# The tail of a one-core ViT layer: who mixes which output tile, and in how many batches the tiles leave

## The chip, the core and the metric

The kernel runs on one core of one Trainium2 chip. A core has a matrix engine (TensorE, PE in the profile, with its weight loads as PEld), a vector engine (VectorE, DVE), a scalar engine (ScalarE, ACT), a general engine (GpSimd, POOL) and a queue engine that issues transfers (SyncE, SP). They run on their own and meet at semaphores. The metric is the device time of one execution in microseconds (us), lower is better.

## What is computed

A patch embedding, an attention with a sigmoid in place of the softmax, a layer norm, a mixture of experts with two of eight experts for each token and one shared expert, and a last layer norm:

```python
h = _L0_tok_ref(x, W, b)                       # 32 images x 36 tokens, width 256
h = _layernorm(h + _L0_attn_ref(h, ...))
# mixture of experts on xf = h, E = 8, K = 2, hidden width 352
scores = softmax(xf @ gate_w.T); _, idx = top_k(scores + gate_b, K)
y = sum over the two chosen e of scores[e] * (silu((xf @ w1[e] + b1[e]) * (xf @ w3[e] + b3[e])) @ w2[e] + b2[e])
z = silu((xf @ sw1 + sb1) * (xf @ sw3 + sb3)) @ sw2 + sb2
out = _layernorm(h + (y + z))
```

(The sum over chosen experts is written in the reference as a product with a mostly zero weight matrix; the lines above are shortened.)

## The kernel before, in words

There are 1152 tokens, nine tiles (`NT`) of 128 tokens by 256 columns of float32. After attention and the first layer norm each tile stands in `resid`. The routed experts work on `R` = 25 row tiles: POOL gathers token rows from DRAM, PE multiplies (`up`, `down`), DVE and ACT gate, and POOL scatters each result tile to `y_rows` in DRAM (`scatter`). The shared expert is cut in nine units (three groups of three tiles, three chunks of the hidden width); eight units are done before the routed loop, the last after it (`shared_up(UNITS - 1)`, line 1225).

What follows the routed loop is the tail, and the change lies in it.

- The shared expert's down product of a tile (`shared_down`, line 1247, three products with K of 128, 128 and 97 rows) goes to a PSUM bank (`y_bank`), and DVE adds `resid` and keeps it in `acc` (`keep_shared`, line 907; `acc` is a view of the buffer that the profile calls hT_acc). For tiles 0 to 5 this is done before and at the start of the routed loop, for tiles 6, 7 and 8 after it.
- SP loads the routed results back, two rows for each token, one transfer of 256 KB for each tile (`yg`, a view of gath; line 423), once all scatters have landed.
- The two routed results are weighted and added to `acc`. There are two ways. A tile in `MIXED` (0, 3 and 6) is mixed by DVE: two scalar_tensor_tensor (`combine`, line 1024), each multiplying a row by its weight and adding. A tile in `SUMMED` (the six others) is summed by PE in a PSUM bank (`sum_of`): an opening product with the identity brings `acc` into the bank (`begin_sum`, line 1359), and two closing products with diagonal matrices of the weights (`diag`, made by ACT, line 675) add the routed rows (`end_sum`, line 1364).
- DVE takes mean and variance of each tile in the order 0 to 8 (`moments2`, lines 1031 and 1033).
- The tiles leave in `BATCHES` (0 to 2, 3 to 6, 7 and 8). For each batch POOL computes the variance plus epsilon (line 524) and its power -0.5 (rstd, line 527). For all but the last it also makes the negated product with the mean (nmr, lines 533 and 536), ACT normalises (line 696), and SP stores the batch to `out` (line 427) when its semaphore is full. The last batch is normalised by DVE itself (`finish`, line 1038).

The order of each engine's work is the order in which the code writes it. `y_ready` is one semaphore that counts the shared and the routed evictions together, so the three late shared tiles are counted behind the 25 routed ones (`shared_place`).

Of the kernel before, what the change touches and what calls it, by code (L numbers as in the profile page):

```python
# [18 lines left out]
def vit_layer(nc, wp_T, small, w1, b1, w3, b3, w2, b2, sw1, sw3, sw2, sb2, out):  # L19
# [33 lines left out]
    MIXED = range(0, NT, NT // DT)  # L53
    SUMMED = [t for t in range(NT) if t not in MIXED]
    BATCHES = [(0, 3), (3, NT - 2), (NT - 2, NT)]
# [13 lines left out]
    with ExitStack() as ctx:  # L69
# [30 lines left out]
        diag = sb("diag", [P, NT - DT, TOP, P])  # L100
# [219 lines left out]
        def shared_place(t):  # L320
            return t if t < SF else t + R

# [27 lines left out]
        def y_bank(t):  # L350

            return ps_hi[:, 0 if t in (1, 3, SF, SF + 2) else 3, 0:D]
# [5 lines left out]
        def sum_of(t):  # L358

            if t not in SUMMED:  # L360
                return acc[:, t, :]
            banks = [ps_hi[:, 2], ps_lo[:, 0], ps_lo[:, 1], ps_hi[:, 1], ps_lo[:, 2], ps_lo[:, 3]]
            return banks[SUMMED.index(t)][:, 0:D]
# [69 lines left out]
        def _(pool):  # L433
# [88 lines left out]
            for i, (a, b) in enumerate(BATCHES):  # L522
# [7 lines left out]
                if b == NT:  # L530
                    continue
# [9 lines left out]
        def _(act):  # L541
# [151 lines left out]
            for i, (a, b) in enumerate(BATCHES[:-1]):  # L693
# [7 lines left out]
        def _(dve):  # L701
# [203 lines left out]
            def keep_shared(t):  # L905
                dve.wait_ge(mm2_done, shared_place(t) + 1)
# [108 lines left out]
            for t in range(SF, NT):  # L1015
                keep_shared(t)


            def combine(t):
                dve.wait_ge(yg_loaded[t], 16)  # L1020
                dve.wait_ge(y_ready, shared_place(t) + 1)
# [23 lines left out]
            finish(len(BATCHES) - 1)  # L1045
# [3 lines left out]
        def _(pe):  # L1049
# [180 lines left out]
            def shared_down(t, chunks=range(NHC)):  # L1230
                g, x = t // GRP, t % GRP * P
                pe.wait_ge(shid_ready, NHC * g + chunks[-1] + 1)
# [8 lines left out]
                elif t == SF - 1:  # L1241
                    pe.wait_ge(y_ready, t)
                else:
                    pe.wait_ge(y_ready, t + R - 1)
                for j in chunks:
                    m = ROWS[j]
                    last = mm(y_bank(t), hsT[0:m, g % 2, j, x:x + P], w2s[0:m, j, SH * D:(SH + 1) * D],  # L1247
                              start=(j == 0), stop=(j == NHC - 1))
                if j == NHC - 1:
                    last.then_inc(mm2_done, 1)  # L1250
# [106 lines left out]
            def begin_sum(t):  # L1357
                pe.wait_ge(y_ready, shared_place(t) + 1)
                mm(sum_of(t), ident[:, :], acc[:, t, :], start=True, stop=False)  # L1359
# [15 lines left out]
            begin_sum(SUMMED[3])  # L1375
            shared_down(SF, range(NHC - 1))
            shared_down(SF + 1, range(NHC - 1))
            shared_down(SF, [NHC - 1])
            shared_down(SF + 1, [NHC - 1])
            shared_down(SF + 2)  # L1380
            pe.wait_ge(sgated_ready, UNITS)
            for t in SUMMED[4:]:
                begin_sum(t)
# [38 lines left out]
```

## Time and profile before

| | us |
|---|---|
| median of 3 runs (lowest, highest) | 233.29 (232.93, 233.44) |
| the profiled execution | 233.04 |
| its span, first to last instruction | 231.2 |
| PE busy in the span | 214.1 (93%) |
| DVE, ACT, POOL busy | 123.6, 93.3, 69.9 |
| mean granted TensorE clock | 0.988 of full speed |

The span's last 20 us look different from the rest: PE is busy until 221.7 us and idle after, and the slices of the transfer engines are full at 213 to 219 (the loads of the routed results) and again behind 227 (the last two stores). All times in the text are us from the span's start, or durations in us.

A timeline row gives the start, the length, the engine, the line, the operation, output and inputs, and the count of records; in brackets the idle time before it and what ended it. PE has two records for each float32 product. Lines of helper functions are those of the helper.

### The profile page before, as it was taken

To read this page: it belongs to the slowest core of one execution; us is meant where nothing else is said; L and a number is where in the kernel's file an instruction comes from. 1 tells how busy PE (TensorE), PEld (TensorE's weight loads), DVE (VectorE), ACT (ScalarE), POOL (GpSimd) and SP (SyncE) were. 2 spreads that over 40 slices of the span, in tenths; PEclk is the share of its full clock that TensorE was granted. 3 is DMA by queue.
4 is the path that set the end of the run, shared out by engine and by line. 5 is a ranking of instruction groups with operands and counts; after the bars stand their busy time and mean duration, and the time that the engine had idled before them with its cause. 6 is when DMAs were issued, how large, how long until landed. Compare 5 with 4: busy or idle time off the path is not lost.

```text
span 231.2 us, 5452 instructions
## 1 busy us (share of the span) xinstructions
PE 214.1 (93%) x1784; PEld 160.6 (69%) x1785; DVE 123.6 (53%) x359; ACT 93.3 (40%) x209; POOL 69.9 (30%) x110
## 2 busy tenths in 40 slices
PE   7999999898999989999999999999999999999930
PEld 7989866665765547766777777777777777786620
DVE  2979357474549798525535435345354353432761
ACT  5863575555651622216544323333243243311041
POOL 7600111121111001231454445535544453231250
PEclk9999999999999999999999999999999999999995
DMA  6999655454468920110122121221221212115824
GB/s 223 352 370 327 197 154 164 130 144 115 143 195 235 347 97 0 48 47 23 48 69 68 56 80 45 67 69 45 68 68 55 82 45 45 45 45 135 298 69 138
DMA packets 20086, 28.63 MB, mean 124 GB/s; under 512 B 1986, under 2 KB 16547, under 8 KB 20067
## 3 DMA queue, kind: packets, MB, share of 16 engines
q1 hardware_dynamic: 17668, 21.82, 29.7%
q0 software_dynamic: 2400, 6.56, 9.4%
q8 instruction: 12, 0.20, 0.3%
q14 instruction: 6, 0.05, 0.1%
HBM read 22.74 MB, written 5.64 MB: 123 GB/s over the span
## 4 chain that ended last, share of the span: by engine, by line
PE 48%; DVE 3%; ACT 1%; POOL 1%; issue 1%; ACTq 0%
PE ps_lo L1177 24%; PE ps_hi L1199 14%; PE ps_hi L1186 3%; PE ps_hi L1164 2%; PE ps_hi L1247 2%; PE ps_lo L1225 1%; DVE hT_acc L1024 1%; DVE stats L1031 1%; PE ps_lo L1359 1%; ACT hT_acc L696 1%; POOL rstd L527 0%; PE ps_lo L1364 0%; DVE hT_acc L907 0%; PE ps_hi L1359 0%; PE ps_hi L1364 0%
## 5 line engine op out<-in xcount | busy, mean ns | idle before, releaser
L1177 PE MATMUL ps_lo<-w,xT 128*128 x200 | 63.2, 459 | 0.3 <-ACT xT L647 0.3
L875 DVE TENSOR_TENSOR work<-ps_lo,scratch 128x352 f32<-128x352 f32 x50 | 23.9, 519 | 51.0 <-PE ps_lo L1177 51.0
L1177 PEld LDWEIGHTS ps_lo<-w,xT 128*128 128x128 f32 x200 | 37.7, 189 | 18.0 <-issue 0.6
L498 POOL DMA_INDIRECT gath<-h_rows,idx x25 | 24.4, 976 | 63.6 <-PE ps_hi L1164 41.6
L1199 PE MATMUL ps_hi<-w2s,hidT 128*128 x150 | 36.4, 379 | 0.0
L506 POOL DMA_INDIRECT y_rows<-yb,dest x25 | 24.7, 986 | 26.1 <-DVE yb L890 26.1
L1199 PEld LDWEIGHTS ps_hi<-w2s,hidT 128*128 128x128 f32 x150 | 26.7, 191 | 2.7
L647 ACT ACTIVATE xT<-ps_hi 128x256 f32<-128x256 f32 x25 | 9.5, 382 | 46.2 <-PE ps_hi L1164 46.2
L1225 PE MATMUL ps_lo<-h1T,w 128*128 128x384 f32 (+1 forms) x72 | 25.6, 495 | 1.1 <-DVE work L901 1.1
L559 ACT ACTIVATE scratch<-ps_lo 36x576 f32<-36x576 f32 x32 | 20.6, 644 | 14.2 <-PE ps_lo L1101 13.8
L653 ACT ACTIVATE work<-work 128x352 f32<-128x352 f32 x25 | 12.4, 497 | 19.2 <-DVE work L883 19.2
L1225 PEld LDWEIGHTS ps_lo<-h1T,w 128*128 128x128 f32 (+1 forms) x72 | 12.3, 181 | 9.5 <-issue 3.0
L883 DVE TENSOR_TENSOR work<-work 128x352 f32<-128x352 f32 x25 | 13.1, 525 | 3.3 <-DVE work L875 1.9
L890 DVE COPY yb<-ps_hi 128x256 f32<-128x256 f32 x25 | 10.6, 425 | 7.0 <-PE ps_hi L1199 7.0
L1247 PE MATMUL ps_hi<-w2s,gath 128*128 128x256 f32 (+1 forms) x54 | 12.9, 383 | 0.6 <-DVE hT_acc L907 0.6
L771 DVE TENSOR_TENSOR scratch<-ps_hi,small_t 128x128 f32<-128x128 f32 x32 | 7.7, 281 | 9.1 <-PE ps_hi L1111 9.1
L478 POOL TENSOR_TENSOR var_eps<-mv,eps 128x1 f32<-128x1 f32 x9 | 1.8, 200 | 35.5 <-DVE mv L789 35.5
L1186 PE MATMUL ps_hi<-ident,work 128*128 128x128 f32 (+1 forms) x75 | 12.3, 272 | 0.0
L611 ACT ACTIVATE work<-ps_lo,small_t 128x384 f32<-128x384 f32 (+1 forms) x9 | 5.2, 578 | 16.9 <-PE ps_lo L1225 16.8
L1247 PEld LDWEIGHTS ps_hi<-w2s,gath 128*128 128x128 f32 (+1 forms) x54 | 10.0, 190 | 2.9 <-issue 1.3
L1126 PE MATMUL ps_hi<-scratch 128*32 128x72 f32 x512 | 11.3, 229 | 0.4 <-issue 0.3
L1164 PEld LDWEIGHTS ps_hi<-ident,gath 128*128 128x128 f32 x50 | 7.0, 140 | 6.2 <-issue 3.6
(172 smaller groups left out, 328.6 us busy)
## 6 DMA issues: line engine op xcount, KB each, us to landing
w<-in_w SPq DMA_DIRECT2D x16, 352.0 KB
scratch<-in_b SPq DMA_DIRECT2D x2, 1408.0 KB, 9.1
gath<-y_rows SPq DMA_DIRECT2D x9, 256.0 KB, 5.0
w2s<-in_w SPq DMA_DIRECT2D x8, 256.0 KB
gath<-in_wp_T SPq DMA_DIRECT2D x2, 864.0 KB, 8.0
gath<-in_wp_T SPq DMA_DIRECT2D x6, 272.0 KB, 3.8
h_rows<-resid SPq DMA_DIRECT2D x9, 128.0 KB, 2.2
gath<-in_wp_T SPq DMA_DIRECT2D x6, 144.0 KB, 4.3
```

What stands on the lines that cost most here:

```text
L498: nc.gpsimd.indirect_dma_start(out=xg[:, r % 2, :], out_offset=None, in_=h1_dram, in_offset=bass.IndirectOffsetOnAxis(ap=idx[:, r:r + 1], ...
L506: nc.gpsimd.indirect_dma_start(out=y_dram, out_offset=bass.IndirectOffsetOnAxis(ap=dest[:, r:r + 1], axis=0), in_=yb[:, r % 2, :], in_offs ...
L559: nc.scalar.activation(att[u][keys, :, queries].rearrange("k (p x) q -> k p x q", p=PAIRS), ps_lo[keys, PAIRS * u:PAIRS * (u + 1), 0:C * H ...
L653: nc.scalar.activation(hid[:, u, :], gated[:, u, :], ACT.Silu).then_inc(hid_ready, 1)
L875: v.tensor_tensor(dst, ps_lo[:, u * 2 + i, 0:HID], b13[:, bass.ds(e * H2 + i * HID, HID)], ALU.add).then_inc(done, 1)
L883: v.tensor_tensor(gated[:, u, :], up1, up3, ALU.mult).then_inc(gated_ready, 1)
L1164: last = nc.tensor.transpose(ps_hi[:, 0, c * P:(c + 1) * P], xg[:, u, c * P:(c + 1) * P], ident[:, :])
L1177: last = mm(ps_lo[:, u * 2 + i, 0:HID], xT[:, u, c * P:(c + 1) * P], w13[:, c, bass.ds(e * H2 + i * HID, HID)], start=(c == 0), stop=(c == ...
L1186: last = nc.tensor.transpose(ps_hi[0:m, 1, j * P:(j + 1) * P], hid[:, u, s:s + m], ident[:, :])
L1199: last = mm(routed_y_bank(r), hidT[0:m, u, j, :], w2s[0:m, j, bass.ds(e * D, D)], start=(j == 0), stop=(j == NHC - 1))
L1225: last = mm(ps_lo[0:rows, 2 * u + j, 0:GT], w13[:, c, at:at + rows], h1T[:, c, g * GT:(g + 1) * GT], start=(c == 0), stop=(c == C - 1))
L1247: last = mm(y_bank(t), hsT[0:m, g % 2, j, x:x + P], w2s[0:m, j, SH * D:(SH + 1) * D], start=(j == 0), stop=(j == NHC - 1))
```

## The change

Four edits, all in the tail.

- `MIXED` becomes (0, 1, 3, 5) and `SUMMED` 2, 4, 6, 7, 8: DVE mixes four tiles, PE sums five. There is one pair of diagonals less.
- The shared down products of tiles 6, 7 and 8 no longer go to a bank of their own and over DVE's `keep_shared`. Their sums are opened with `resid`, and the shared products are added in the same bank (`add_shared`). The three `keep_shared` go.
- `BATCHES` becomes 0 to 2, 3 to 5, 6 and 7, and 8. ACT normalises the first two batches, DVE the last two; POOL computes rstd for four batches, and there are four stores.
- `shared_place` falls away, since all waits on `y_ready` for a shared tile now are for tiles 0 to 5.

```diff
-    MIXED = range(0, NT, NT // DT)
+    MIXED = (0, 1, 3, 5)
-    BATCHES = [(0, 3), (3, NT - 2), (NT - 2, NT)]
+    BATCHES = [(0, 3), (3, 6), (6, NT - 1), (NT - 1, NT)]
...
-            return ps_hi[:, 0 if t in (1, 3, SF, SF + 2) else 3, 0:D]
+            return ps_hi[:, 0 if t in (1, 3) else 3, 0:D]
...
-            banks = [ps_hi[:, 2], ps_lo[:, 0], ps_lo[:, 1], ps_hi[:, 1], ps_lo[:, 2], ps_lo[:, 3]]
+            banks = [ps_hi[:, 2], ps_lo[:, 0], ps_lo[:, 1], ps_hi[:, 1], ps_hi[:, 0]]
...
-                if b == NT:
+                if a >= 6:
                     continue
...
-            for i, (a, b) in enumerate(BATCHES[:-1]):
+            for i, (a, b) in enumerate(BATCHES[:2]):
...
-            for t in range(SF, NT):
-                keep_shared(t)
...
-            finish(len(BATCHES) - 1)
+            finish(2)
+            finish(3)
...
+            def add_shared(t, chunks):
+                pe.wait_ge(shid_ready, NHC * (t // GRP) + chunks[-1] + 1)
+                for j in chunks:
+                    x = t % GRP * P
+                    mm(sum_of(t), hsT[0:ROWS[j], t // GRP % 2, j, x:x + P], w2s[0:ROWS[j], j, SH * D:(SH + 1) * D],
+                       start=False, stop=False)
...
             def begin_sum(t):
-                pe.wait_ge(y_ready, shared_place(t) + 1)
-                mm(sum_of(t), ident[:, :], acc[:, t, :], start=True, stop=False)
+                if t < SF:
+                    pe.wait_ge(y_ready, t + 1)
+                mm(sum_of(t), ident[:, :], acc[:, t, :] if t < SF else resid[:, t, :], start=True, stop=False)
...
-            begin_sum(SUMMED[3])
-            shared_down(SF, range(NHC - 1))
-            shared_down(SF + 1, range(NHC - 1))
-            shared_down(SF, [NHC - 1])
-            shared_down(SF + 1, [NHC - 1])
-            shared_down(SF + 2)
-            pe.wait_ge(sgated_ready, UNITS)
-            for t in SUMMED[4:]:
-                begin_sum(t)
+            begin_sum(SF + 1)
+            pe.wait_ge(y_ready, SF + R - 1)
+            begin_sum(SF + 2)
+            for t in range(SF, NT):
+                add_shared(t, range(NHC - 1))
+            for t in range(SF, NT):
+                add_shared(t, [NHC - 1])
             for t in SUMMED:
                 end_sum(t)
```

PE's order from the last shared up product to the first closing product, before. L1247 are the shared down products, L1359 the openings, L1364 the closings; the number behind yg_loaded is the tile.

```order
L1359 MATMUL ps_hi<-hT_acc,ident 128x256 [waits y_ready]
L1247 MATMUL ps_hi<-w2s,gath 128x256 [waits y_ready,shid_ready]
L1247 MATMUL ps_hi<-w2s,gath 128x256
L1247 MATMUL ps_hi<-w2s,gath 128x256 [waits y_ready,shid_ready]
L1247 MATMUL ps_hi<-w2s,gath 128x256
L1247 MATMUL ps_hi<-w2s,gath 128x256 [waits y_ready,shid_ready] x3
L1247 MATMUL ps_hi<-w2s,gath 128x256 x2
L1359 MATMUL ps_lo<-hT_acc,ident 128x256 [waits y_ready,sgated_ready]
L1359 MATMUL ps_lo<-hT_acc,ident 128x256 [waits y_ready]
L1364 MATMUL ps_hi<-gath,diag 128x256 [waits yg_loaded1]
```

The same place in the changed kernel, where L1248 is `add_shared`:

```order
L1359 MATMUL ps_hi<-resid,ident 128x256
L1359 MATMUL ps_hi<-resid,ident 128x256 [waits y_ready]
L1248 MATMUL ps_lo<-w2s,gath 128x256 [waits shid_ready]
L1248 MATMUL ps_lo<-w2s,gath 128x256
L1248 MATMUL ps_hi<-w2s,gath 128x256 [waits shid_ready]
L1248 MATMUL ps_hi<-w2s,gath 128x256
L1248 MATMUL ps_hi<-w2s,gath 128x256 [waits shid_ready]
L1248 MATMUL ps_hi<-w2s,gath 128x256
L1248 MATMUL ps_lo<-w2s,gath 128x256 [waits shid_ready]
L1248 MATMUL ps_hi<-w2s,gath 128x256 [waits shid_ready] x2
L1364 MATMUL ps_hi<-gath,diag 128x256 [waits yg_loaded2]
```

The waits for DVE's evictions (y_ready) between the shared products are gone, as are the two openings behind them; the one y_ready left is for a routed eviction. The first closing product is tile 2's instead of tile 1's.

DVE's order from tile 4's statistics to tile 8's, before. L1024 is `combine`, L1031 and L1033 are `moments2`.

```order
L1031 BN_STATS stats2<-ps_lo 128x6 [waits sum_done]
L1033 BN_AGGR mv2<-stats2 128x2 [waits stats2_ready]
L1031 BN_STATS stats2<-ps_hi 128x6 [waits sum_done]
L1033 BN_AGGR mv2<-stats2 128x2 [waits stats2_ready]
L1024 SCALAR_TENSOR_TENSOR hT_acc<-gath,rw,hT_acc 128x256 [waits rw_ready,y_ready,yg_loaded6]
L1024 SCALAR_TENSOR_TENSOR hT_acc<-gath,rw,hT_acc 128x256 [waits mix0_ready]
L1031 BN_STATS stats2<-hT_acc 128x6 [waits mix_ready]
L1033 BN_AGGR mv2<-stats2 128x2 [waits stats2_ready]
L1031 BN_STATS stats2<-ps_lo 128x6 [waits sum_done]
L1033 BN_AGGR mv2<-stats2 128x2 [waits stats2_ready]
L1031 BN_STATS stats2<-ps_lo 128x6 [waits sum_done]
L1033 BN_AGGR mv2<-stats2 128x2 [waits stats2_ready]
```

And in the changed kernel, from tile 4's statistics to tile 8's (L1019, L1026 and L1028 are the same operations):

```order
L1026 BN_STATS stats2<-ps_lo 128x6 [waits sum_done]
L1028 BN_AGGR mv2<-stats2 128x2 [waits stats2_ready]
L1019 SCALAR_TENSOR_TENSOR hT_acc<-gath,rw,hT_acc 128x256 [waits rw_ready,y_ready,yg_loaded5]
L1019 SCALAR_TENSOR_TENSOR hT_acc<-gath,rw,hT_acc 128x256 [waits mix0_ready]
L1026 BN_STATS stats2<-hT_acc 128x6 [waits mix_ready]
L1028 BN_AGGR mv2<-stats2 128x2 [waits stats2_ready]
L1026 BN_STATS stats2<-ps_lo 128x6 [waits sum_done]
L1028 BN_AGGR mv2<-stats2 128x2 [waits stats2_ready]
L1026 BN_STATS stats2<-ps_hi 128x6 [waits sum_done]
L1028 BN_AGGR mv2<-stats2 128x2 [waits stats2_ready]
L1026 BN_STATS stats2<-ps_hi 128x6 [waits sum_done]
L1028 BN_AGGR mv2<-stats2 128x2 [waits stats2_ready]
```

The mixed tile of this stretch is now tile 5 and stands ahead of three summed tiles, where tile 6 was mixed behind a summed tile 5.

## Rows read from the trace of the kernel before

**Rows 1.** Chain of waits, 205 to 232: start, length, engine, output, line.

```profile
224.47 0.60 ACT hT_acc L696
...
225.53 0.94 ACT hT_acc L696 x2
```

**Rows 2.** DVE's timeline, 203 to 232: start, length, line, operation.

```profile
217.59 0.43 DVE L1031 BATCH_NORM_STATS2 stats<-ps_lo 128x6 f32<-128x256 f32 x1 [0.21 <-PE ps_lo L1364]
...
218.16 1.00 DVE L1024 SCALAR_TENSOR_TENSOR hT_acc<-gath,rw,hT_acc 128x256 f32<-128x256 f32 x2
...
219.76 0.40 DVE L1031 BATCH_NORM_STATS2 stats<-ps_lo 128x6 f32<-128x256 f32 x1
...
220.84 1.01 DVE L1024 SCALAR_TENSOR_TENSOR hT_acc<-gath,rw,hT_acc 128x256 f32<-128x256 f32 x2
...
222.34 0.18 DVE L1033 BATCH_NORM_AGGREGATE mv<-stats 128x2 f32<-128x6 f32 x1
...
225.40 0.99 DVE L1038 TENSOR_SCALAR hT_acc<-ps_lo,mv,rstd 128x256 f32<-128x256 f32 x2 [1.81 <-POOL rstd L527]
```

**Rows 3.** POOL's timeline, 203 to 232; last row: nine rstd of one column.

```profile
218.32 0.37 POOL L524 TENSOR_TENSOR var_eps<-mv,eps 128x3 f32<-128x3 f32 x1 [9.33 <-DVE mv L1033]
...
222.87 1.01 POOL L527 TENSOR_TENSOR rstd<-var_eps,half_neg 128x4 f32<-128x4 f32 x1
...
224.24 0.20 POOL L536 TENSOR_TENSOR nmr<-nmr,neg_one 128x4 f32<-128x4 f32 x1
...
224.66 0.70 POOL L527 TENSOR_TENSOR rstd<-var_eps,half_neg 128x2 f32<-128x2 f32 x1
...
L481 POOL TENSOR_TENSOR rstd<-var_eps,half_neg x9: 548/561/674, 33.5 to 69.7; 128x1 f32<-128x1 f32 x9
```

**Rows 4.** PE's timeline, 203 to 232; last row: its weight loads (PEld).

```profile
209.71 0.59 PE L1359 MATMUL ps_hi<-hT_acc,ident 128*128 128x256 f32 x2
...
213.07 1.53 PE L1247 MATMUL ps_hi<-w2s,gath 128*128 128x256 f32 x6 [0.18 <-DVE hT_acc L907]
...
217.73 1.13 PE L1364 MATMUL ps_lo<-gath,diag 128*128 128x256 f32 x4 [0.18 <-DMA gath<-y_rows]
...
219.68 1.99 PE L1364 MATMUL ps_lo<-gath,diag 128*128 128x256 f32 x8
...
219.67 1.59 PEld L1364 LDWEIGHTS ps_lo<-gath,diag 128*128 128x128 f32 x8 [0.35 <-DMA gath<-y_rows]
```

**Rows 5.** Loads of tiles 0 and 2: issue ns, start; us to landing.

```profile
L423 SPq DMA_DIRECT2D gath<-y_rows x1: 339/339/339, 210.5 to 210.5; - x1
...
DMA to landing us min/median/max: 2.6/2.6/2.6
...
L423 SPq DMA_DIRECT2D gath<-y_rows x1: 432/432/432, 211.3 to 211.3; - x1
...
DMA to landing us min/median/max: 5.0/5.0/5.0
```

**Rows 6.** The three output stores: issue ns, first and last start; us to landing.

```profile
L427 SPq DMA_DIRECT2D out<-hT_acc x3: 389/389/509, 222.0 to 226.9; - x3
...
DMA to landing us min/median/max: 2.5/3.0/3.8
```

**Rows 7.** Busy us by stretch: PE, PEld, DVE, ACT, POOL, PEclk, DMA, GB/s.

```profile
223.20:224.20 1.00, 0.00 (x0) 0.00 (x0) 0.35 (x2) 0.00 (x0) 0.89 (x2) 1.00 0.93 317
...
227.40:229.60 2.20, 0.00 (x0) 0.00 (x0) 0.00 (x0) 0.00 (x0) 0.00 (x0) 0.50 1.00 338
...
213.30:215.10 1.80, 1.74 (x8) 1.18 (x7) 0.51 (x3) 0.00 (x0) 0.00 (x0) 1.00 0.88 205
215.10:219.00 3.90, 3.70 (x16) 2.90 (x17) 3.42 (x10) 0.00 (x0) 0.59 (x2) 1.00 0.94 347
```

**Rows 8.** PE's timeline, 0 to 14.

```profile
6.67 0.45 PE L1062 MATMUL ps_hi<-first_lo,first_hi 128*128 128x288 f32 x1
...
9.11 0.29 PE L1062 MATMUL ps_hi<-first_hi 128*128 128x288 f32 x1
```

More of the change, by code:

```diff
@@ L99, in vit_layer @@
         yb = sb("yb", [P, 2, D])
-        diag = sb("diag", [P, NT - DT, TOP, P])
+        diag = sb("diag", [P, NT - len(MIXED), TOP, P])
         ident = sb("ident", [P, P])
@@ L318, in vit_layer @@
         UNITS = NT // GRP * NHC
-        def shared_place(t):
-            return t if t < SF else t + R
         LOOP0 = 4
@@ L905, in keep_shared @@
             def keep_shared(t):
-                dve.wait_ge(mm2_done, shared_place(t) + 1)
+                dve.wait_ge(mm2_done, t + 1)
                 v.tensor_tensor(acc[:, t, :], y_bank(t), resid[:, t, :], ALU.add).then_inc(y_ready, 1)
@@ L1014, in _ @@
             shared_gate(UNITS - 1)
-            for t in range(SF, NT):
-                keep_shared(t)
             def combine(t):
                 dve.wait_ge(yg_loaded[t], 16)
-                dve.wait_ge(y_ready, shared_place(t) + 1)
+                dve.wait_ge(y_ready, t + 1)
                 dve.wait_ge(rw_ready, 1)
@@ L1228, in shared_up, with shared_down @@
                         last.then_inc(sup_done, 1)
-            def shared_down(t, chunks=range(NHC)):
+            def shared_down(t):
                 g, x = t // GRP, t % GRP * P
-                pe.wait_ge(shid_ready, NHC * g + chunks[-1] + 1)
+                pe.wait_ge(shid_ready, NHC * (g + 1))
                 if t == 0:
@@ L1242, in shared_down @@
                     pe.wait_ge(y_ready, t)
[L1243 to L1246, printed above, removed]
+                for j, m in enumerate(ROWS):
                     last = mm(y_bank(t), hsT[0:m, g % 2, j, x:x + P], w2s[0:m, j, SH * D:(SH + 1) * D],
                               start=(j == 0), stop=(j == NHC - 1))
-                if j == NHC - 1:
-                    last.then_inc(mm2_done, 1)
+                last.then_inc(mm2_done, 1)
+            def add_shared(t, chunks):
[4 more added lines that the diff above has]
+                       start=False, stop=False)
             base = ps_hi[:, 2, :]
```

## The prediction

> **What bounds the kernel now.** I read the page first, then the chain of waits for the last 26 us, then the timelines of DVE, POOL, ACT and PE there, the landings of the transfers, and busy time by stretch. Up to 210 us PE is the engine that decides, and nothing of the change lies on its path there. The end is another matter: the chain goes over DVE's statistics of tile 6, POOL's four small operations, four ACT normalisations up to 226.47 [rows 1 to 3], and then the output stores. Four facts of this stretch carry the argument.
>
> First, DVE is full from 217.6 on: a tile that it mixes itself costs 1.60 (218.16 to 219.76), a tile summed by PE costs 0.54 (219.76 to 220.84 for two) [rows 2]. Second, the routed results come back slowly. Tile 2's load is issued at 211.3 and lands 5.0 later, at 216.3; PE's sum of tile 4 begins on its landing at 217.73 and that of tile 7 at 219.67, so a tile lands every 0.65: tile 3 at 217.1, tile 5 at 218.4, tile 6 at 219.0, tile 8 at 220.3 [rows 4, 5]. Third, POOL works its chain one batch after the other: the middle batch's rstd starts at 222.87, its last product ends at 224.44, only then does the last batch's variance come, and its rstd runs from 224.66 to 225.36 though DVE had the statistics at 223.6 (DVE is released by it at 225.40) [rows 2, 3]. Fourth, the last two stores (768 KiB) go out at 226.5 and 226.9, their data flows from 227.4 at 338 GB/s, and the last lands 3.8 after its issue, at 230.7; the span ends 0.5 later at 231.2 [rows 6, 7].
>
> **The change part by part.**
>
> PE. Three openings of a sum with a finished tile and nine shared products with three evictions between them become two openings with the residual and the same nine products, now straight into the sum. Three products took 1.53 with their start-up, so 0.51 each at most; eleven from 209.71 on end at 215.3 at the latest [rows 4]. Before, the last three products only ended at 214.6, with one eviction and two openings still to come. Whatever PE gains there is worth nothing: the first closing product of the new order is tile 2's, and that waits for the landing at 216.3. It takes 1.13 as tile 4's did after its landing [rows 4], so tile 2's statistics begin at 216.3 + 1.13 + 0.03 = 217.5, against 217.59 before [rows 2]: 0.1 gained. The closings of 4, 6, 7 and 8 follow on their landings and end by 222, each before DVE asks.
>
> DVE. The three evictions go, and tile 1 is mixed instead of summed. Tile 0's data is there at 213.1 (issue 210.5, landing 2.6) [rows 5], so tiles 0 and 1 take 3.2 of a stretch that is 4.4 long before 217.5: hidden, with 1.2 to spare. From 217.5: tile 2 0.54 (its aggregate starting 0.03 sooner than that sum, which I neglect), tile 3 1.60, tile 4 0.54, then tile 5's aggregate starts 1.50 after its first product, as tile 6's did (220.84 to 222.34) [rows 2]. That is 217.5 + 0.57 + 1.60 + 0.54 + 1.50 = 221.7. Before, the middle batch ended with tile 6's aggregate at 222.34: 0.64 earlier, 0.54 of it because the batch has two mixed tiles and one summed where it had two and two. Tiles 6 to 8 (three summed) end at 223.4, against 223.6.
>
> POOL. The middle batch has three columns. The rstd operation takes 0.56 for one column (median of nine), 0.70 for two and 1.01 for four [rows 3], so 0.86 for three, 0.15 less. It ends its chain at 224.44 - 0.64 - 0.15 = 223.65. The batch of tiles 6 and 7 then has variance and rstd as the last batch had: end 224.57 (before 225.36). The added batch of tile 8 costs one variance and one rstd more, about 0.2 + 0.08 + 0.56 = 0.85, ending at 225.4. That is hidden by DVE's two normalisations of tiles 6 and 7, which run 224.6 to 225.6 (0.99 for two [rows 2]); tile 8 follows to 226.1. Before, DVE ended at 226.39.
>
> ACT. Three normalisations instead of four save 0.47 more (0.94 for two): 226.47 - 0.64 - 0.15 - 0.47 = 225.2 [rows 1]. Two fewer diagonals early on save nothing, PE does not wait for them.
>
> SP. The middle store (384 KiB instead of 512) is issued at 225.2, the store of tiles 6 and 7 when DVE has them at 225.65, the added one of tile 8 at 226.1. Data flows 0.9 after the first issue (226.5 to 227.4 before [rows 6, 7]), from 226.1; each later one is in the queue before the one ahead has drained, so 786 KB at 338 GB/s take 2.33 without a gap: 228.45, against 229.75. What follows the bulk is not known for the new sizes. The last store before trailed it by 0.95; the first store (384 KiB, 2.5 from issue to landing) by 2.5 - 0.9 - 1.16 = 0.44 [rows 6]. With 0.95 the last landing is 229.4 and the gain 1.3; with 0.44 it is 1.8. I take 0.95, the nearer row, since it too belongs to a small store behind others. A third reading goes by landings: 384 KiB land 2.5 after issue (227.7), the next 256 KiB came 1.2 after its forerunner (229.5 to 230.7), and tile 8's 128 KiB costs between 0.6 and 1.2 more: 229.5 to 230.1, a gain of 0.6 to 1.2. That is the upper end of the range.
>
> The sum against the profiled execution: 233.04 - 1.3 = 231.75. That execution lay 0.25 under the median of the runs, so the forecast of the median is 232.0.
>
> **Two places where a rule bears on it.** POOL's first operation of batch 0 took 0.37, from 218.32 to 218.69, while DVE's product of tile 3 (two tensors from SBUF) held 218.16 to 218.66; undisturbed it took 0.20 [rows 2, 3]. The Trainium skill, "SBUF — State Buffer", section "Who interferes with whom", says that a VectorE instruction with two SBUF inputs and a GpSimd instruction that reads SBUF exclude each other, whichever began first holding the port to its end; by that rule, the trace agrees. In the new order tile 5's first product would start at 220.2 while POOL's last small operation of batch 0 runs about 220.18 to 220.38. By the rule DVE waits 0.2 there and the sum is 232.2; by the rows, which show no DVE delay, it is 232.0.
>
> The last two stores' data followed one another without a gap at 338 GB/s [rows 7]. The same page, section "The DMA setup-cost knee", states about 2 us fixed for each transfer and advises the largest single one, which speaks against cutting the tail in two. Paid beside the data it changes nothing; an estimate from that page with the fixed part paid once more behind the data is 228.1 + 2.3 = 230.4 for the last landing, and 232.95 for the time.
>
> **The rivals.**
> - A shorter trail (gain 1.8): 231.5. For it: the first store's 0.44 [rows 6]. Against: that store was alone.
> - Stores pay by piece: gain 0.6 to 1.2, and 0.4 if the last is served wholly after the others (their bulk ends at 228.05; 0.9 to the first byte, 0.39 of data and 0.95 of trail make 230.3); time 232.1 to 232.9. For it: 1.2 between the last two landings where the data needs 0.78. Against: the share of 1.00 over 227.4 to 229.6 [rows 7].
> - The change does not give PE what it says: in its new pause of 1 to 1.7 us the granted clock falls to half (1.2 GHz) and each closing pair takes up to double, 1.75 for 0.87 (products of one shape are recorded at 0.45 near 6.7, soon after PE's start, and 0.29 at 9.1 [rows 8]). The sums of tiles 2 to 8 then end at 218.1, 219.8, 221.6, 223.3 and 225.1, tile 8 is normalised at 227.4, lands near 230.1, and the time is 232.7. Against: PE's last records end at 221.67 and 223.2 to 224.2 still reads 1.00 [rows 4, 7].
> - Slower: the loads slip. DVE now mixes tiles 0 and 1 from 213.1 on, in just the stretch (213.3 to 215.1) in which the loads run at 205 GB/s instead of 347 [rows 7]. If the mixing reads slow them, tile 2's landing slips, and it has no slack: each us costs one, all through DVE's queue. A slip of 1.3 eats the gain, from 1.75 the kernel is slower, at 2 it reads 234.0. The present dip costs 1.8 x (1 - 205/347) = 0.74, so it would have to be over three times as deep. Against: from 215.1 to 219.0 DVE was 88% busy, mixing too, and the loads held 347.
>
> **How the numbers follow.** Forecast as reckoned (own range 231.7 to 232.4) 0.55; shorter trail 0.14; by piece 0.18; clock 0.05; slipped loads 0.05; 0.03 for anything else. About 0.2% (0.47 us) can be told from no change. Faster therefore holds the forecast, the shorter trail, most of the by-piece case and the clock case: 0.84. Within 0.2%: the worst of the by-piece case and a slip near 1.3: 0.11. Slower: 0.05. The range 231.2 to 232.9 leaves out about 0.1 on either side.
>
> **What would show it.** Right: PE pauses before tile 2's first closing product, which starts at the landing near 216.3; tile 2's statistics at 217.5; POOL's rstd of the middle batch near 222.2 at about 0.86; the middle store issued near 225.2, the last near 226.1; last landing near 229.4. Wrong: PE closing products twice as long and PEclk under 1.00 before 222; tile 2 landing after 216.8; a mixed tile over 1.7; rstd of one column longer than 0.8; or more than 1.2 between the last two landings.

## The result: faster by 2.4 us, outside the forecast range

The changed kernel takes 230.93 us (median of 6 runs, 230.34 to 231.56), the kernel before 233.37 (6 runs, 232.93 to 233.99): ratio 0.9893, 95% interval 0.9873 to 0.9914. Forecast were 232.0 and a range of 231.2 to 232.9. Measured once more, in another session, it was 231.44 against 233.08, ratio 0.9931 (0.9915 to 0.9948). The direction was right and both measurements are clear of no change; the gain was 1.6 to 2.4 where 1.3 was forecast. The second measurement lies inside the forecast range, the first 0.3 below it.

The profiled execution took 230.86, its span 229.1. DVE's timeline of the changed kernel (start, length, engine, line, operation, tiles), which answers to [rows 2]:

```profile
213.00 1.00 DVE L1019 SCALAR_TENSOR_TENSOR hT_acc<-gath,rw,hT_acc 128x256 f32<-128x256 f32 x2 [2.01 <-DMA gath<-y_rows]
...
216.66 0.43 DVE L1026 BATCH_NORM_STATS2 stats<-ps_hi 128x6 f32<-128x256 f32 x1 [0.36 <-PE ps_hi L1364]
...
217.23 1.00 DVE L1019 SCALAR_TENSOR_TENSOR hT_acc<-gath,rw,hT_acc 128x256 f32<-128x256 f32 x2
...
219.38 1.00 DVE L1019 SCALAR_TENSOR_TENSOR hT_acc<-gath,rw,hT_acc 128x256 f32<-128x256 f32 x2
...
220.88 0.18 DVE L1028 BATCH_NORM_AGGREGATE mv<-stats 128x2 f32<-128x6 f32 x1
...
223.77 0.54 DVE L1033 TENSOR_SCALAR hT_acc<-ps_lo,mv,rstd 128x256 f32<-128x256 f32 x1 [1.12 <-POOL rstd L524]
224.24 0.98 DVE L1033 TENSOR_SCALAR hT_acc<-ps_hi,mv,rstd 128x256 f32<-128x256 f32 x2
```

POOL's, which answers to [rows 3]:

```profile
217.39 0.37 POOL L521 TENSOR_TENSOR var_eps<-mv,eps 128x3 f32<-128x3 f32 x1 [8.54 <-DVE mv L1028]
217.85 1.14 POOL L524 TENSOR_TENSOR rstd<-var_eps,half_neg 128x3 f32<-128x3 f32 x1
...
219.35 0.20 POOL L533 TENSOR_TENSOR nmr<-nmr,neg_one 128x3 f32<-128x3 f32 x1
...
221.41 0.85 POOL L524 TENSOR_TENSOR rstd<-var_eps,half_neg 128x3 f32<-128x3 f32 x1
...
222.62 0.19 POOL L533 TENSOR_TENSOR nmr<-nmr,neg_one 128x3 f32<-128x3 f32 x1
...
223.04 0.70 POOL L524 TENSOR_TENSOR rstd<-var_eps,half_neg 128x2 f32<-128x2 f32 x1
...
223.97 0.56 POOL L524 TENSOR_TENSOR rstd<-var_eps,half_neg 128x1 f32<-128x1 f32 x1
```

PE's, which answers to [rows 4]:

```profile
209.56 1.03 PE L1359 MATMUL ps_hi<-resid,ident 128*128 128x256 f32 x4
...
213.45 1.02 PE L1248 MATMUL ps_hi<-w2s,gath 97*128 97x256 f32 x4
215.49 1.13 PE L1364 MATMUL ps_hi<-gath,diag 128*128 128x256 f32 x4 [1.01 <-DMA gath<-y_rows]
...
219.18 1.89 PE L1364 MATMUL ps_hi<-gath,diag 128*128 128x256 f32 x8
```

The load of tile 2 (issue, then us from issue to landing), which answers to the second half of [rows 5], and the four stores ([rows 6]):

```profile
L420 SPq DMA_DIRECT2D gath<-y_rows x1: 432/432/432, 211.2 to 211.2; - x1
...
DMA to landing us min/median/max: 4.3/4.3/4.3
```

```profile
L424 SPq DMA_DIRECT2D out<-hT_acc x4: 344/388/489, 221.1 to 225.7; - x4
...
DMA to landing us min/median/max: 2.5/2.8/3.2
```

Busy time by stretch (PE, PEld, DVE, ACT, POOL, PEclk, DMA share, GB/s), as in [rows 7]:

```profile
213.30:215.10 1.80, 1.17 (x6) 0.69 (x4) 1.69 (x5) 0.00 (x0) 0.00 (x0) 1.00 0.93 290
215.10:219.00 3.90, 3.05 (x12) 2.07 (x13) 3.30 (x10) 0.00 (x0) 1.52 (x2) 1.00 0.87 317
...
221.00:223.00 2.00, 0.07 (x1) 0.00 (x0) 1.55 (x7) 0.28 (x2) 1.59 (x5) 1.00 0.47 159
223.00:225.00 2.00, 0.00 (x0) 0.00 (x0) 1.23 (x3) 1.39 (x3) 1.41 (x3) 0.66 0.11 37
```

The reader sees the pause of PE (1.01 before 215.49), the mixed tiles at the old 1.60 each (217.23 to 218.83 for tile 3), POOL's three-column rstd of the middle batch at 0.85, the added one-column rstd at 0.56, and DVE released at 223.77 where it was 225.40. Step by step, with the landings and issues of the third column read one by one:

| | forecast | measured | difference |
|---|---|---|---|
| tile 2 lands | 216.3 | 215.45 | -0.85 |
| its statistics begin | 217.5 | 216.66 | -0.84 |
| tile 5's aggregate begins | 221.7 | 220.88 | -0.82 |
| POOL's chain of the middle batch ends | 223.65 | 222.81 | -0.84 |
| DVE ends | 226.1 | 225.22 | -0.88 |
| middle store issued | 225.2 | 224.41 | -0.79 |
| last landing | 229.4 | 228.7 | -0.7 |

The miss sits at the head of the chain: every later step is off by about the same 0.8 (0.70 to 0.88). The chain of waits of the changed kernel passes through it:

```profile
211.17 4.28 DMA gath<-y_rows
...
215.49 1.15 PE ps_hi L1364 x4
...
216.66 0.44 DVE stats L1026
```

Tile 2's load took 4.3 from its issue where it had taken 5.0, and the whole tail began 0.14 sooner (its issue at 211.17 against 211.31). In [rows 7] the loads ran at 205 GB/s between 213.3 and 215.1; here at 290.

### The profile page after: what moved, and what is told of

The parts are those of the page before. It is cut to its first block, busy times and chain, and to the rows that moved or that the text cites. A ratio compares the mean times of both kernels' runs of the same rounds, so it can differ in the third digit from the quotient of the medians.

```text
span 229.1 us, 5435 instructions
## 1 busy us (share of the span) xinstructions
PE 212.2 (93%) x1778; PEld 159.1 (69%) x1779; DVE 123.8 (54%) x359; ACT 92.3 (40%) x206; POOL 70.5 (31%) x112
## 4 chain that ended last, share of the span: by engine, by line
PE 45%; DMA 3%; DVE 3%; POOL 1%; issue 1%; ACT 0%; SPq 0%; DVEq 0%
PE ps_lo L1173 24%; PE ps_hi L1195 14%; PE ps_hi L1182 3%; PE ps_hi L1160 2%; DMA gath<-y_rows 2%; DMA y_rows<-yb,dest 1%; DVE hT_acc L1019 1%; DVE stats L1026 1%; POOL rstd L524 1%; PE ps_hi L1364 0%; DVE hT_acc L1033 0%; PE ps_lo L1359 0%; SPq L420 0%; ACT diag L672 0%; DVE work L880 0%
## 5 line engine op out<-in xcount | busy, mean ns | idle before, releaser
L556 ACT ACTIVATE scratch<-ps_lo 36x576 f32<-36x576 f32 x32 | 20.6, 644 | 14.2 <-PE ps_lo L1097 13.8
L656 ACT ACTIVATE hidT<-ps_hi 128x256 f32<-128x256 f32 x25 | 9.6, 383 | 3.8 <-PE ps_hi L1182 3.4
L1122 PEld LDWEIGHTS ps_hi<-scratch 128*32 128x32 f32 x512 | 8.6, 110 | 3.2 <-issue 3.2
```

Of the source, the lines that this page charges most:

```text
L556: nc.scalar.activation(att[u][keys, :, queries].rearrange("k (p x) q -> k p x q", p=PAIRS), ps_lo[keys, PAIRS * u:PAIRS * (u + 1), 0:C * H ...
L1122: last = mm(ps_hi[32 * g:32 * g + 32, 0, c * TT:(c + 1) * TT], vt[u][:, h * 32:(h + 1) * 32], att[u][:, (p * C + c) * HPP + a, :], start=( ...
```

## The experiments

Two figures describe the loads of a run: how long after its own issue tile 2 landed, and how long after the first load's issue tile 8 landed, the last. Both are free of shifts of the start.

**What slows the loads before?** The first suspect was seen in the transfer queues. In the kernel before, a fetch of 16 KiB of instructions falls in the middle of the loads. The first line below counts all packets of the stretch 213 to 214, the second those of the instruction queue; the second fence is the seventh load's issue, which took 2.0 us instead of 0.43:

```profile
DMA packets 117, 0.22 MB, mean 217 GB/s; under 512 B 18, under 2 KB 18, under 8 KB 116
...
q8 instruction: 1, 0.02, 9.8%
```

```profile
L423 SPq DMA_DIRECT2D gath<-y_rows x1: 2003/2003/2003, 213.2 to 213.2; - x1
...
DMA to landing us min/median/max: 5.8/5.8/5.8
```

In the changed kernel it comes ahead of the loads (stretch 206 to 207):

```profile
DMA packets 46, 0.14 MB, mean 139 GB/s; under 512 B 15, under 2 KB 15, under 8 KB 45
...
q8 instruction: 1, 0.02, 5.9%
```

Both kernels once more, and the change in two parts (each cut shows the main line; the loops over `BATCHES` in POOL's, ACT's and DVE's code are edited to fit, as in the change itself):

> The kernel before, once more. Observed so far: in its first profile a 16 KiB fetch of instructions took 1.56 us on one transfer engine at 213.3, the loads ran at 205 GB/s from 213.3 to 215.1, the seventh load's issue took 2.0 instead of 0.43, and tile 2 landed 5.0 after its issue (4.3 in the changed kernel, where the fetch fell at 206.6, before the loads). Theory A (fetch): where the fetch falls is not tied to the change; if it falls outside 210.5 to 219 here, tile 2 lands 4.2 to 4.4 after its issue and the span is about 230.4; if inside, 4.8 to 5.1 and about 231.2. Theory B (evictions): the three DVE evictions of shared products and PE's waits slow the loads; tile 2 lands 4.8 to 5.1 after its issue wherever the fetch falls.

> The changed kernel, once more. Theory A: tile 2 lands 4.2 to 4.4 after its issue if the instruction fetch lies outside 210.3 to 218, and later (about 5.0), with a span near 229.9, if it lies inside. Theory B: 4.2 to 4.4 wherever the fetch falls.

```diff
# only_batches: on the kernel before
-    BATCHES = [(0, 3), (3, NT - 2), (NT - 2, NT)]
+    BATCHES = [(0, 3), (3, 6), (6, NT - 1), (NT - 1, NT)]
```

> The kernel before with the new BATCHES alone (0-2, 3-5, 6-7, 8); tiles 0, 3, 6 mixed, shared products over DVE as before. From the trace of before: tile 5's aggregate starts at 220.73, POOL's chain for three columns ends about 222.7, ACT's three normalisations about 224.4, middle store issued 224.45; tile 8's statistics end 223.6, POOL's rstd for tiles 6 and 7 about 224.1, for tile 8 about 224.9, DVE normalises 224.1 to 225.6; 0.9 to the first byte + 2.33 + 0.95 gives a last landing at 228.6 and a gain of 2.0 against before (same loads). If instead the two mixed tiles of the middle batch were the point of the change, the batches alone would give under 0.7.

```diff
# mixed_added: on the changed kernel
-    BATCHES = [(0, 3), (3, 6), (6, NT - 1), (NT - 1, NT)]
+    BATCHES = [(0, 3), (3, NT - 2), (NT - 2, NT)]
```

> The changed kernel with the old BATCHES (0-2, 3-6, 7-8): the four mixed tiles and the shared products in the sum banks, nothing else. With loads as in the changed kernel: middle batch ends with tile 6's aggregate at 221.4, POOL's chain for four at 223.5, ACT at 225.5, stores 225.5 and 225.9, last landing 3.8 later at 229.7: a gain of 1.0 against before, of which 0.8 would be the loads. Theory B expects the fast loads here too (no evictions); theory A only if the fetch falls outside them.

Measured against the kernel before at 233.08: before again 1.0004 (0.9987 to 1.002), changed again 0.9931, batches alone 0.9944 (0.9924 to 0.9965), mixed and added alone 0.9954 (0.9937 to 0.9971). So each half gives 1.1 to 1.3 us; together they gave 1.6 when measured beside them, less than their sum. The batches alone did on the trace what was expected: stores issued at 224.2 and 225.5, last landing 228.5 against 224.45, 225.6 and 228.6. But that execution (230.89) was the quickest of nine with a median of 231.78, so the expected 2.0 is confirmed as a mechanism and not as a size. The mixed and added tiles without the batches issued their last two stores at 225.88 and 226.31 and the last landed at 230.15: 1.0 later than in the changed kernel of the same session (229.1), which is what the batches bring there. That the two mixed tiles of the middle batch were the point of the change is refuted.

The fetch went with the code of the tail: it came at 213.9 in the kernel before and 213.3 with the batches alone, 206.8 and 206.5 in the two with the changed tail.

**Length of the code, and the evictions put back.**

```diff
# pad_end: on the changed kernel, at the end of PE's code
+            for _ in range(12):
+                mm(ps_lo[:, 3, 0:P], warm[:, :], warm[:, :], start=True, stop=True)
# evict_back (and evict_back2): on the changed kernel, DVE, behind the last shared gate
+            for t in range(SF, NT):
+                v.tensor_tensor(acc[:, t, :], ps_hi[:, 3, 0:D], resid[:, t, :], ALU.add)
```

> The changed kernel with twelve small bf16 products behind PE's last closing product, into a bank nobody reads: PE's work up to there is the same, only its code is about as long as that of the kernel before. In two profiles of the changed kernel the late 16 KiB fetch of instructions came at 206.6 and 206.8, in three with before's PE code at 213.3, 213.9 and 213.3, each time at the same point of PE's stream. Theory A (fetch): if the length of PE's code places the fetch, it now comes near 213, tile 8 lands 9.8 to 10.0 after the first load's issue instead of 9.1 to 9.5, tile 2 later by 0.5 to 0.8, and the span is 0.5 to 0.8 longer, with no eviction in the kernel. If the fetch stays at 206.7, the padding tells nothing of it. Theory B (evictions): loads as in the changed kernel in either case.

> The changed kernel with three DVE evictions of a PSUM bank plus resid into unused tiles, run from about 211.1 to 212.5, while the loads begin (as the removed ones, of the same shape; the numbers are not used). Theory B: the loads slow down, tile 2 lands 4.8 to 5.1 after its issue and the span is 0.5 to 0.8 longer. Theory A: loads as in the changed kernel (tile 2 at 4.3 to 4.6, tile 8 at 9.1 to 9.5 after the first issue), no change in time, since DVE idles there.

> The changed kernel with the three DVE evictions put back, once more, since the first look lay between the theories (tile 2 4.8 after its issue, tile 8 9.6 after the first issue, fetch at 207.0). Theory B: 4.8 to 5.1 and 9.6 to 10.0 again. Theory C (scatter): anywhere in 4.1 to 4.8 and 9.0 to 9.6.

The padding left the fetch at 206.6 and the time at 0.9906 (0.987 to 0.9941): it tells only that twelve products behind the last one cost nothing. With the evictions put back the fetch stayed outside (207.0 and 207.5), and yet tile 2 landed 4.8 and 5.2 after its issue, tile 8 9.6 and 9.9 after the first. That speaks for the evictions. In evict_back2 DVE ran them while the first loads were under way; its timeline (211 to 214), and tile 2's load in the same execution:

```profile
211.72 1.07 DVE L1013 TENSOR_TENSOR hT_acc<-ps_hi,resid 128x256 f32<-128x256 f32 x3
213.80 0.48 DVE L1021 SCALAR_TENSOR_TENSOR hT_acc<-gath,rw,hT_acc 128x256 f32<-128x256 f32 x1 [1.00 <-DMA gath<-y_rows]
```

```profile
L420 SPq DMA_DIRECT2D gath<-y_rows x1: 432/432/432, 212.0 to 212.0; - x1
...
DMA to landing us min/median/max: 5.2/5.2/5.2
```

In time evict_back measured 0.9914 (0.9883 to 0.9945), between the two measurements of the changed kernel, so the price is too small to be told there.

**Moving the fetch.** Fewer or more of the 37 small products that warm PE up shift everything behind them in PE's code, each by two instructions. These kernels change only `WARM`; their start differs, so only the loads are compared.

```diff
# after_warm13, 17, 21, 25, 30 on the changed kernel; before_warm45, 55, 67 on the kernel before
-        WARM = 37
+        WARM = 13
```

> The changed kernel with 13 instead of 37 warm-up products at PE's start (48 instructions fewer ahead of everything), so that the same place of PE's code is reached that much later in its work. Theory A (fetch): the late fetch, at 206.6 to 207.0 in five kernels with the changed tail, moves to 212 to 214, into the loads; tile 8 then lands 9.7 to 10.1 after the first load's issue (9.0 to 9.6 without it) and tile 2 4.9 to 5.2 after its own, though nothing else in the tail differs. Theory C (chance: landings scatter by 0.5 whatever the fetch does): 9.0 to 9.6. If the fetch stays near 206.7 the run tells only of the scatter. The whole time is not compared, since the start is another one.

> The kernel before with 67 instead of 37 warm-up products (60 instructions more ahead of everything; the start is some 3 us longer, the whole time is not compared). Theory A: the fetch, at 213.3 to 213.9 with before's tail, moves ahead of the loads, and tile 8 lands 9.0 to 9.6 after the first load's issue, tile 2 4.1 to 4.8 after its own. Theory B (evictions slow the loads): 9.75 to 10.0, as before, wherever the fetch falls.

> The changed kernel with 25 warm-up products (24 instructions fewer in front). With 13 the late fetch went past the loads, to 220.3, and with 37 it is at 206.6 to 207.5. If it now falls between 211 and 218: theory A (fetch) expects tile 8 to land 9.7 to 10.1 after the first load's issue (9.0 to 9.5 in seven kernels without fetch in the loads and without evictions) and tile 2 or 3 to be late (5.0 to 5.2 after its own issue); theory B (evictions alone) 9.0 to 9.5. If it falls elsewhere: 9.0 to 9.5 by both.

> The changed kernel with 30 warm-up products (14 instructions fewer in front), the same question at another place: with the fetch between 211 and 218, theory A expects tile 8 at 9.7 to 10.1, theory B at 9.0 to 9.5; with the fetch elsewhere both expect 9.0 to 9.5.

> The kernel before with 55 warm-up products (36 instructions more in front). With 67 the fetch came at 207.0, tile 2 landed 4.3 after its issue and tile 8 9.6 after the first. With the fetch ahead of the loads again, theory A expects 4.1 to 4.6 and 9.2 to 9.6; theory B expects 5.0 to 5.2 and 9.75 to 10.0 since the evictions are in place. With the fetch still in the loads both expect 9.75 to 10.0.

> The changed kernel with 21 warm-up products. Theory A (fetch): if the late fetch falls behind the first load's issue and ahead of the last landing (expected near 212 to 215), tile 8 lands 9.7 to 10.1 after the first load's issue. Theory B (only evictions slow the loads): 9.0 to 9.5 as in nine kernels with the changed tail. Fetch elsewhere: 9.0 to 9.5 by both.

> The changed kernel with 17 warm-up products, the fetch expected near 213 to 218. Theory A: tile 8 9.7 to 10.1 after the first load's issue if the fetch is inside the loads; less if it comes after most of the data has moved. Theory B: 9.0 to 9.5.

> The kernel before with 45 warm-up products. With 55 and 67 the fetch came at 207.0, tile 8 landed 9.3 and 9.6 after the first issue, with 37 it came at 213.3 to 213.9 and tile 8 at 9.75 and 10.0. Theory A: 9.2 to 9.6 with the fetch ahead of 210, 9.7 to 10.1 with the fetch inside. Theory B: 9.7 to 10.1 either way.

Three of these took the fetch out of the loads with before's evictions in place, and one (21 products) brought it into the loads without any. The queue of the kernel before with 55 products, stretch 207 to 208, and its tile 2, back at 4.4:

```profile
DMA packets 46, 0.14 MB, mean 139 GB/s; under 512 B 15, under 2 KB 15, under 8 KB 45
...
q8 instruction: 1, 0.02, 7.6%
```

```profile
L423 SPq DMA_DIRECT2D gath<-y_rows x1: 432/432/432, 211.8 to 211.8; - x1
...
DMA to landing us min/median/max: 4.4/4.4/4.4
```

All nineteen profiles, with the landings of tile 2 and tile 8 as defined above (with 17 products the fetch came at 219.3, when nearly all data had moved, and is counted as outside):

| evictions | fetch in the loads | kernels | tile 2 | tile 8 | mean of tile 8 |
|---|---|---|---|---|---|
| no | no | changed, a_again, mixed_added, pad_end, three_mixed, three_mixed_pairs, after_warm13, 17, 25, 30 | 4.1 to 4.7 | 9.0 to 9.5 | 9.3 |
| yes | no | evict_back, evict_back2, before_warm45, 55, 67 | 4.8, 5.2, 4.9, 4.4, 4.3 | 9.6, 9.9, 9.7, 9.3, 9.6 | 9.6 |
| no | yes | after_warm21 | 4.5 | 9.6 | 9.6 |
| yes | yes | before, b_again, only_batches | 5.0, 5.2, 3.6 | 9.8, 10.1, 9.8 | 9.9 |

Neither theory holds alone. Theory A (the fetch as the only cause) expected 9.2 to 9.6 for before_warm45 and got 9.7, and 9.7 to 10.1 for after_warm21 and got 9.6. Theory B (the evictions as the only cause) expected 9.7 and more for before_warm55 and 67 and got 9.3 and 9.6. Each seems to add about 0.3 and the two together 0.6, with a scatter of 0.2 from execution to execution. That they add is the simplest reading of nineteen executions and is not shown: the groups of three and of one are too small for it, and the case of the fetch alone rests on one. In only_batches tile 2 itself came early (3.6) and tile 3 was the late one, 5.2 after its issue. Why the new tail moves the fetch by 6.7 us, though PE's code up to there is almost the same (2317 records before, 2316 after, ahead of the last shared up product), stays open: the padding behind the end did not move it, and with 30, 25, 21, 17 and 13 products it came at 208.0, 210.3, 215.4, 219.3 and 220.3.

**What an earlier landing is worth.** It is worth something only with PE's new order. With before's order PE has one eviction, two openings and tile 1's closing pair between its last shared product and tile 2's sum, and that sum follows on tile 1's without a wait. The kernel before itself, and then the one with 55 products, whose tile 2 had landed at 216.1, 0.9 before its sum began at 216.96. Each L1364 x4 is a tile's closing pair, tile 1's first:

```profile
215.66 1.03 PE L1364 MATMUL ps_hi<-gath,diag 128*128 128x256 f32 x4
216.53 1.03 PE L1364 MATMUL ps_lo<-gath,diag 128*128 128x256 f32 x4
```

```profile
216.10 1.03 PE L1364 MATMUL ps_hi<-gath,diag 128*128 128x256 f32 x4
216.96 1.89 PE L1364 MATMUL ps_lo<-gath,diag 128*128 128x256 f32 x8
...
218.03 0.43 DVE L1031 BATCH_NORM_STATS2 stats<-ps_lo 128x6 f32<-128x256 f32 x1 [0.21 <-PE ps_lo L1364]
```

Cut at tile 2's statistics, the tail has two parts. The first column runs from the first load's issue to these statistics, the second from them to the last landing:

| kernels | first load issued to tile 2's statistics | statistics to last landing |
|---|---|---|
| before, before_warm45, 55, 67 | 7.1 each | 13.2 |
| b_again | 7.3 | 13.2 |
| only_batches | 7.1 | 11.4 |
| mixed_added | 6.7 | 13.2 |
| changed, a_again, pad_end | 6.3, 6.5, 6.2 | 12.0 to 12.1 |
| evict_back, evict_back2 | 6.9, 7.2 | 12.0 |
| three_mixed | 6.6 | 10.9 |
| three_mixed_pairs | 6.7 | 10.0 |

With before's order the first part is 7.1 in five profiles of six, whether tile 2 lands 4.5 (only_batches) or 5.9 (before) after the first load's issue; with the new order it is the landing plus 1.2. The second part hardly scatters (13.18 to 13.21 in five profiles of before's tail, 12.02 to 12.07 in nine of the changed one). There the batches alone bring 1.8, the mixed and added tiles alone bring nothing, and beside the new batches they cost 0.65: the middle batch has one mixed tile in only_batches and two in the changed kernel. What the mixed and added half gives lies, by these traces, in the first part, where PE no longer holds tile 2's sum back.

**The clock rival.** One of these runs shows, unasked, the case that the prediction weighed at 0.05. With 25 products the changed kernel's PE stood still for 2.39 before tile 2's sum. Its timeline, and busy time by stretch (PEclk is the sixth figure behind the length):

```profile
217.90 1.26 PE L1364 MATMUL ps_hi<-gath,diag 128*128 128x256 f32 x4 [2.39 <-DMA gath<-y_rows]
219.65 3.23 PE L1364 MATMUL ps_lo<-gath,diag 128*128 128x256 f32 x8 [0.49 <-DMA gath<-y_rows]
222.72 1.89 PE L1364 MATMUL ps_hi<-gath,diag 128*128 128x256 f32 x8
```

```profile
218.00:219.00 1.00, 1.00 (x4) 0.58 (x4) 0.72 (x3) 0.00 (x0) 0.00 (x0) 0.89 0.92 307
219.00:220.00 1.00, 0.51 (x2) 0.35 (x2) 0.77 (x3) 0.00 (x0) 0.07 (x1) 0.50 0.89 344
```

The granted clock fell within 218 to 219 (mean 0.89) and reads 0.50 (1.2 GHz) in 219 to 220. The two sums behind the first took 3.23 where two take 1.99 [rows 4], and DVE waited 0.31 for the first of these. From tile 2's landing to the last store's it took 13.8 where the changed kernel took 13.3, so the fall cost 0.5. In the changed kernel itself the pause was 1.01, and PEclk reads 1.00 until 223 and 0.66 from 223 to 225, when PE had ended. The longest pause without a fall was 1.87 (evict_back2).

**What is left in the tail.** Two versions that go on from the changed kernel.

```diff
# three_mixed
-    MIXED = (0, 1, 3, 5)
+    MIXED = (0, 1, 3)
-            banks = [..., ps_hi[:, 1], ps_hi[:, 0]]
+            banks = [..., ps_hi[:, 1], ps_hi[:, 0], ps_lo[:, 2]]
...
+            pe.wait_ge(sgated_ready, UNITS)
+            begin_sum(SF + 2)
+            add_shared(SF + 2, range(NHC - 1))
# three_mixed_pairs: that, and
-    BATCHES = [(0, 3), (3, 6), (6, NT - 1), (NT - 1, NT)]
+    BATCHES = [(0, 3), (3, 5), (5, 7), (7, NT)]
-                if a >= 6:
+                if a >= 5:
```

> The changed kernel with MIXED = (0, 1, 3): tile 5 is summed by PE too (six sums, the sixth in a bank of ps_lo opened after the last shared gate). DVE has 0.54 instead of 1.60 for tile 5, so the middle batch ends 1.06 earlier, and so do POOL's chain, ACT and the stores, as long as PE's sums keep up: from tile 2's landing at 215.5 six sums of 0.87 end at 221.2, DVE's last aggregate follows at 221.6 instead of 222.5. Theory (DVE's queue and POOL's chain behind the middle batch set the end): 0.9 to 1.1 faster than the changed kernel. Rival (the store's queue or PE's sums set it): 0 to 0.4 faster.

> Tiles 0, 1, 3 mixed and the batches 0-2, 3-4, 5-6, 7-8. From the trace of the kernel with three mixed tiles (middle batch's last aggregate at 220.35, stores issued at 223.85, 224.29, 225.17, last landing 228.2): the second batch is ready at 219.81, POOL's chain for two columns ends 221.6, ACT's two normalisations 222.65; POOL's rstd for 5 and 6 about 222.5, for 7 and 8 about 223.7; DVE normalises the last two until 224.7, last store issued 224.75, and lands 2.65 later at 227.4: 0.8 faster than three mixed tiles with the batches 3-5, 6-7, 8, and about 1.2 faster than the changed kernel. Rival (the last stores are held by fixed costs of each, not by when they are issued): 0.2 or less.

Three mixed tiles: 0.9888 (0.9858 to 0.9919) against 0.9906 for the padded changed kernel of the same session. By these ratios they are 0.4 us apart, by the medians 0.05 (230.75 and 230.80), and the intervals overlap. Its loads happened to be slower in the profile (tile 2 at 216.0 against 215.4); counted from tile 2's landing the last store lands after 12.2 instead of 13.3. So the chain shortens by the 1.1 that were expected, but the time doesn't tell the two kernels apart.

With pairs of tiles as batches the time is 229.75 (229.5 to 230.25, 4 runs) against 233.29 before, ratio 0.9858 (0.9841 to 0.9875): the lowest of all. From tile 2's landing to the last store's it takes 11.2. The four stores land after 2.3 to 2.6 each, none of them behind another, where the last two of before took 3.0 and 3.8; POOL's timeline shows three batches of two columns at 0.70:

```profile
L424 SPq DMA_DIRECT2D out<-hT_acc x4: 372/380/389, 221.3 to 224.3; - x4
...
DMA to landing us min/median/max: 2.3/2.5/2.6
```

```profile
219.97 0.70 POOL L524 TENSOR_TENSOR rstd<-var_eps,half_neg 128x2 f32<-128x2 f32 x1
...
221.44 0.69 POOL L524 TENSOR_TENSOR rstd<-var_eps,half_neg 128x2 f32<-128x2 f32 x1
...
222.56 0.70 POOL L524 TENSOR_TENSOR rstd<-var_eps,half_neg 128x2 f32<-128x2 f32 x1
```

The expected 0.8 against three_mixed came out as 0.9 on the traces (from tile 2's landing, 11.2 against 12.2) and, over the sessions, as 0.003 of the time (0.7 us), with overlapping intervals. The rival of fixed costs for each store falls: the last store (256 KiB, issued at 224.3) landed at 226.9, three_mixed's (128 KiB, issued at 225.2) at 228.1.

## Why the prediction was wrong

**The step that failed** is the landing of tile 2, "the first closing product of the new order is tile 2's, and that waits for the landing at 216.3". The sum took the loads as they were in the trace of before. They were not the same in the changed kernel: the landing came at 215.45, 0.85 sooner, 0.14 of it a tail that began sooner. The change removes three DVE evictions and moves an instruction fetch, and both beside the loads went with later landings; that these two are the whole cause is not shown, since landings scatter by 0.2 and more within one group of kernels. The prediction had seen the dip at 213.3 to 215.1 and asked only whether the change would deepen it, as its slower rival; that it could go away, which was worth the same number with the other sign (1.8 x (1 - 205/347) = 0.74), it did not weigh. A dip whose cause was not known should have widened the range downward to 231.2 - 0.7.

**Smaller terms.** The step from the profiled execution to the median was 0.25 in the prediction, as for before; the changed kernel's profiled execution lay only 0.07 under its median. From 232.0 to 230.93 are 1.07: 0.84 from tile 2's statistics (0.14 of it the earlier start), 0.18 from this step, 0.11 from the part of an execution outside the span (1.87 before, 1.76 here) and 0.08 from rounding (before's last landing was 230.77, taken as 230.7), less 0.14 since the statistics to the last landing took 12.04 where 11.9 were forecast.

**"Whatever PE gains there is worth nothing" fell with the landing.** It holds for a landing at 216.3 only. PE's last shared product ended at 214.5 (215.3 at the latest was reckoned), and the first sum began on its landing at 215.49. With before's order it could not have begun there: before's statistics came 7.1 after the first load's issue however early tile 2 landed, the changed kernel's after 6.3. So the 0.8 need both, the earlier landing and PE's shorter order. In the kernel before the two limits lay together: PE was ready for tile 2's sum at 216.53 and the tile had landed at 216.36.

**DVE's steps: right in size.** From tile 2's statistics to tile 5's aggregate 4.22 passed, forecast 4.2. The four mixed tiles took 1.60, the summed 0.54. With the batches alone the same stretch took 3.14 (217.13 to 220.27), since only tile 3 was mixed in it: this part of the gain is the batches', and mixing tile 5 gave some of it back.

**POOL: right.** 0.85 for three columns (0.86 forecast), the added batch hidden behind DVE: its rstd ended at 224.53, before DVE came to tile 8.

**The wait of 0.2 on DVE did not come.** Tile 5's first product (219.38) did meet POOL's last operation of batch 0 (219.35 to 219.55), as the second calculation assumed, and both took their usual time, 1.00 for the two products and 0.20. The other way round the two engines did touch: POOL's first operation of the batch again took 0.37 beside a product with two SBUF inputs (217.39, the product from 217.23), and the three-column rstd behind it 1.14, where the middle batch's took 0.85 beside statistics that read PSUM. The Trainium skill, "SBUF — State Buffer", section "Who interferes with whom", has either engine block the other, whichever was second: these rows show POOL waiting for DVE, and not DVE for POOL.

**The stores: right.** From the middle store's issue to the last landing 4.3 passed, forecast 4.2, so the data did flow without gaps and the trail was again about a microsecond. The cases "shorter trail" and "by piece" did not occur here; and no transfer was paid for again behind the data. The Trainium skill, "SBUF — State Buffer", section "The DMA setup-cost knee", advises the largest single transfer. It is not borne out in this tail, where the prediction's estimate by it was 232.95: the batches alone, with four stores for three, gave 1.3 us, and the pairs had the lowest ratio of all.

**The rivals.** The clock did not fall in the pause of the changed kernel; it did in a sister kernel with a pause of 2.4. The slipped loads went the other way.

## What to carry to other kernels

When a chain starts at a transfer, ask what else runs in that stretch and whether the change touches it, and let a dip in the bandwidth whose cause is unknown widen the range on both sides. Before calling a gain on an engine worthless because it ends in a wait, ask how close the wait and the work were before: here they lay 0.2 apart, and when the transfer came sooner the engine's gain was needed to use it. At the end of a kernel count backward from the last store to the batch that holds the small serial engine (POOL here) and to the number of tiles in it: cutting the batches gave 1.3 us by itself, while handing a fourth tile to DVE gave nothing behind tile 2's statistics. Compare executions from a common event (here tile 2's statistics), since most of the scatter lay ahead of it; but take the size of a gain from timed rounds, since one execution lay 0.9 us beside its kernel's median.

## What the runs showed of the hardware

- The 16 KiB instruction fetch of the tail took 0.93 to 1.6 us as one packet. Where it falls moved with the length of PE's code ahead of it (206.6 with 37 warm-up products, 215.4 with 21) and repeated within 0.6 us for the same code (213.3 and 213.9; 206.6 and 206.8).
- DVE evictions beside loads from DRAM went with landings later by about 0.3 (five profiles with evictions and without the fetch, mean 9.6, against ten without either, 9.3). The Trainium skill, "SBUF — State Buffer", section "Who interferes with whom", says that a transfer never contends with a computing engine; these means speak against it, with a scatter of 0.2 that does not make it certain.
- After a pause of 2.39 PE's granted clock read 0.50 within two sums, and two sums took 3.23 instead of 1.99; after pauses of 1.01 and 1.87 it stayed at 1.00.
